# First layer of a two-layer tower: another order of turns, scores and pixel work, and the distances' column term from bfloat16 products of three exact parts

**Profile.** The page is one execution under the profiler, slowest core; times in us unless marked ns, Lnnn a source line. Parts: engine busy times, 40 slices in busy tenths (PEclk is TensorE's granted clock), DMA queues, the critical chain, the costliest instruction groups (busy, mean ns, idle before and its releaser), DMA issues. The chain is left out here.

```text
span 1578.2 us, 30453 instructions
## 1 busy us (share of the span) xinstructions
PE 1386.9 (88%) x9020; PEld 1196.2 (76%) x9020; DVE 1039.9 (66%) x3999; ACT 885.2 (56%) x2030; POOL 527.0 (33%) x558
## 2 busy tenths in 40 slices
PE   2799989989984888788888869997999999999998
PEld 2698889888984566555666547775999999999997
DVE  0566665667565887879877577422777777777776
ACT  2467766657653476776667769511444444444443
POOL 0111220222122155333552410002556555655563
PEclk9999999989876899999999989997999999999999
DMA  5303321331014514331332244573111111111110
GB/s 170 140 1 144 129 73 70 135 115 41 21 42 117 175 47 115 94 98 40 113 94 62 62 121 124 153 240 122 32 46 34 41 45 44 36 40 45 45 35 15
DMA packets 171402, 130.68 MB, mean 83 GB/s; under 512 B 10325, under 2 KB 166276, under 8 KB 168628
## 3 DMA queue, kind: packets, MB, share of 16 engines
q1 hardware_dynamic: 171316, 129.70, 27.3%
HBM read 96.87 MB, written 32.81 MB: 82 GB/s over the span
## 5 line engine op out<-in xcount | busy, mean ns | idle before, releaser
L1833 PE MATMUL ps_f<-f_xnT_parts,l_wide 128*128 128x384 f32 x891 | 180.1, 346 | 1.6 <-DVE f_h L2059 1.6
L1821 POOL TENSOR_TENSOR f_lexp<-f_consts,f_lsub 128x24 f32<-128x24 f32 x33 | 137.8, 4177 | 90.2 <-DVE f_lsub L2009 90.2
L1833 PEld LDWEIGHTS ps_f<-f_xnT_parts,l_wide 128*128 128x128 f32 x891 | 151.3, 188 | 1.8 <-issue 1.8
L1050 POOL TENSOR_TENSOR expert_rows_parts<-expert_rows,expert_rows_parts 98x512 fp32r<-98x512 f32 x64 | 82.1, 1284 | 199.5 <-ACT expert_rows_parts L1228 199.5
L433 PE MATMUL ps_tokens<-pixelsT,patch_wT 112*128 112x224 f32 (+1 forms) x560 | 137.7, 400 | 10.0 <-ACT pixelsT L565 6.1
L433 PEld LDWEIGHTS ps_tokens<-pixelsT,patch_wT 112*128 112x128 f32 (+1 forms) x560 | 117.5, 217 | 15.5 <-ACT pixelsT L565 7.8
L1919 ACT ACTIVATE f_gate<-ps_f 128x384 f32<-128x384 f32 x132 | 65.0, 492 | 104.3 <-PE ps_f L1833 103.2
L1093 PE MATMUL ps_e_ring<-expert_hidden,e_w 128*128 128x392 f32 x256 | 102.4, 530 | 21.4 <-ACT expert_hidden L1210 20.9
L386 POOL TENSOR_TENSOR ln_var_eps<-ln_meanvar,ln_eps 99x4 f32<-99x4 f32 x64 | 13.3, 208 | 299.9 <-DVE ln_meanvar L721 298.8
L1843 PE MATMUL ps_f<-l_down,f_hidden 128*128 128x128 f32 x792 | 110.2, 283 | 0.0
L1110 PE MATMUL ps_e_ring<-expert_rows_parts,onehot 98*99 98x256 f32 x512 | 75.2, 293 | 33.0 <-ACT expert_rows L1223 14.9
(11 more groups left out here) (211 smaller groups left out, 3547.3 us busy)
## 6 DMA issues: line engine op xcount, KB each, us to landing
pixels<-in_x SPq DMA_DIRECT2D x24, 1200.5 KB
toeplitz<-scratch_apad SPq DMA_DIRECT2D x128, 153.1 KB
wanted_tokens<-scratch_slots SPq DMA_DIRECT2D x16, 606.4 KB
scratch_h<-front_rows SPq DMA_DIRECT2D x8, 792.0 KB
scratch_xn<-xn SPq DMA_DIRECT2D x8, 792.0 KB
xn_rows<-scratch_xn SPq DMA_DIRECT2D x8, 792.0 KB
h_rows<-scratch_h SPq DMA_DIRECT2D x8, 792.0 KB
front_rows<-scratch_xs SPq DMA_DIRECT2D x16, 396.0 KB
```

Source lines behind the costliest of these rows:

```text
L1050: nc.gpsimd.tensor_tensor(vp[:, b % 2, :, 1, :], vr_[:, b % 2, :, :], vp[:, b % 2, :, 0, :].bitcast(F32), ALU.subtract).then_inc(vlr, 1)
L1821: nc.gpsimd.tensor_tensor(lexp[:, :, :].rearrange("p j e -> p (j e)"), cons[:, 2, :], lsub[:, :, :].rearrange("p j e -> p (j e)"), ALU.pow ...
L1833: x = nc.tensor.matmul(psum(s)[:, 0:COL], w["wide"][:, a, c], xnp[:, b, :], start=p == 0, stop=p == 2)
```

**Old kernel.**

| what | value |
|---|---|
| median of 3 executions | 1575.24 us (1574.97 to 1579.73) |
| the profiled execution, its own time | 1580.28 us |
| its span in the profile | 1578.2 us |
| TensorE busy in the span | 1386.9 us, 88% |
| VectorE, ScalarE, GpSimd busy | 1039.9, 885.2, 527.0 us |
| mean granted TensorE clock | 0.941 of full speed |

**Computes.**

```python
def _L0_tok_ref(img, W, b, token, pos):          # 64 images, 3x196x196, 196 patches of 588 values
    patches = img.reshape(Bn, C, N_P, P, N_P, P)
    patches = patches.transpose(0, 2, 4, 1, 3, 5).reshape(Bn, N_P * N_P, IN_DIM)
    tokens = jnp.einsum('bsd,hd->bsh', patches, W) + b
    cls = jnp.broadcast_to(token[None, :, :], (Bn, 1, HID))
    return jnp.concatenate([cls, tokens], axis=1) + pos
def _L0_attn_ref(x):                              # x is (64, 197, 128)
    sq = jnp.sum(x * x, axis=-1)
    dots = jnp.einsum('bse,bte->bst', x, x)
    dist2 = sq[:, :, None] + sq[:, None, :] - 2.0 * dots
    dist2 = jnp.maximum(dist2, 0.0)
    K = jnp.exp(-GAMMA * dist2)                   # GAMMA = 1.0
    attn = jax.nn.softmax(K, axis=-1)
    return jnp.einsum('bst,bte->bse', attn, x)
h = _L0_tok_ref(...)
h = h + _L0_attn_ref(_layernorm(h, axis=-1))
h = h + _L0_ffn_ref(_layernorm(h, axis=-1), ...)  # its router scores are computed in the same stage
...                                               # second layer
```

**Patch.** The column term of the distances is no longer a product of -0.5 with the squared, turned rows. GpSimd splits minus half of the squared norm of every token into three parts that are bfloat16 values, TensorE turns them beside the last "turn", ScalarE copies the turned rows as bfloat16, and two bfloat16 products per half image against a mask of zeros and ones add the three parts. ScalarE's four Square passes per group go. The masks are built once by GpSimd ahead of the first pixel transposes, which wait for them. "dots" waits for all four turns instead of its own. M(g+1, 0) moves ahead of the last "scores" turn, T(g+1, 1) behind the first "turn", and the last "turn" behind the pixel work f[2]; ScalarE's order follows.

```diff
--- before.py
+++ after.py
@@ -263,14 +263,18 @@
         h = l.sb("h", [TP, GI, 2, D])
         xn = l.sb("xn", [TP, GI, 2, D])
         xnT = l.sb("xnT", [D, GI, SP])
-        sqT = l.sb("xnT_sq", [D, GI, SP])
+        part = l.sb("neg_half_sq_parts", [TP, 2, 3, GI])
+        rest = l.sb("neg_half_sq_rest", [TP, GI, 2])
+        round16 = l.sb("neg_half_sq_bf16", [TP, 2, GI, 2], BF16)
+        cols = l.sb("neg_half_sq_rows", [6 * GI, TP], BF16)
+        whichf = l.sb("image_mask_fp32", [6 * GI, 2, GI, TP])
+        which = l.sb("image_mask", [6 * GI, 2, GI, TP], BF16)
         dist = l.sb("neg_half_dist", [TP, GI, 2, SP])
         wgt = l.sb("attn_weights", [TP, GI, 2, SP])
         h1 = front[0:TP, 0:GI * 2 * D].rearrange("p (b q d) -> p b q d", b=GI, q=2)
         xn1 = l.sb("xn1", [TP, GI, 2, D])
         xn1T = l.sb("xn1T", [D, GI, SP])
         wg = l.sb("router_w", [D, E0])
-        nhalf = l.sb("minus_half", [D, TP])
         st = l.sb("ln_stats", [TP, 8, 4, 6])
         mv = l.sb("ln_meanvar", [TP, 8, 4, 2])
         rstd = l.sb("ln_rstd", [TP, 8, 4])
@@ -303,6 +307,7 @@
         score_done, sqr, cutr = l.sem("score_done"), l.sem("sq_ready"), l.sem("cut_ready")
         mvr, rsr, epsr, pgo = l.sem("meanvar_ready"), l.sem("rstd_ready"), l.sem("vareps_ready"), l.sem("p1_powers")
         held, sv, shr = l.sem("p1_dve_held"), l.sem("p1_softmax"), l.sem("shift_ready")
+        partr = l.sem("parts_ready")
 
 
 
@@ -369,7 +374,13 @@
 
             @block.gpsimd
             def _(pool):
-                nc.gpsimd.memset(nhalf[:, :], -0.5).then_inc(cst, 1)
+                nc.gpsimd.memset(whichf[:, :, :, :], 0.0).then_inc(cst, 1)
+                for i in range(6):
+                    pool.wait_ge(cst, i + 2)
+                    nc.gpsimd.affine_select(out=whichf[:, i // 3, :, :], in_=whichf[:, i // 3, :, :], compare_op=ALU.not_equal, fill=1.0,
+                                            base=-GI * i, pattern=[[-1, GI], [0, TP]], channel_multiplier=1).then_inc(cst, 1)
+                pool.wait_ge(cst, 8)
+                nc.gpsimd.tensor_copy(which[:, :, :, :], whichf[:, :, :, :]).then_inc(cst, 1)
                 nc.gpsimd.memset(h0T[:, :, SP - 1:SP], 0.0).then_inc(cst, 1)
                 nc.gpsimd.memset(wgt[:, :, :, SP - 1:SP], 1.0).then_inc(cst, 1)
                 nc.gpsimd.memset(mhalf[:, :], -0.5).then_inc(pgo, 1)
@@ -392,9 +403,27 @@
                         pool.wait_ge(shr, 8 * g + 2 * k + 1)
                         nc.gpsimd.tensor_tensor(shift[:, k, :], nmean[:, k, :], rstd[:, j, :], ALU.mult).then_inc(shr, 1)
 
+                def three_parts(g):
+
+                    turn = lambda x: x.rearrange("p b q -> p q b")
+                    zeros = zerot[:, 0:2].unsqueeze(1).broadcast_to([TP, GI, 2])
+                    pool.wait_ge(sqr, 4 * g + 4)
+                    nc.gpsimd.tensor_tensor(round16[:, 0, :, :], nhsq[:, :, :], zeros, ALU.add).then_inc(partr, 1)
+                    pool.wait_ge(partr, 6 * g + 1)
+                    nc.gpsimd.tensor_tensor(rest[:, :, :], nhsq[:, :, :], round16[:, 0, :, :], ALU.subtract).then_inc(partr, 1)
+                    pool.wait_ge(partr, 6 * g + 2)
+                    nc.gpsimd.tensor_tensor(round16[:, 1, :, :], rest[:, :, :], zeros, ALU.add).then_inc(partr, 1)
+                    if not (isinstance(g, int) and g == 0):
+                        pool.wait_ge(xtr, 4 * g)
+                    nc.gpsimd.tensor_tensor(part[:, :, 0, :], turn(round16[:, 0, :, :]), turn(zeros), ALU.add).then_inc(partr, 1)
+                    pool.wait_ge(partr, 6 * g + 3)
+                    nc.gpsimd.tensor_tensor(part[:, :, 1, :], turn(round16[:, 1, :, :]), turn(zeros), ALU.add).then_inc(partr, 1)
+                    nc.gpsimd.tensor_tensor(part[:, :, 2, :], turn(rest[:, :, :]), turn(round16[:, 1, :, :]), ALU.subtract).then_inc(partr, 1)
+
                 coefficient_root(nc, pool, co, 0)
                 for k in range(4):
                     rstds(0, k, True)
+                three_parts(0)
                 coefficient_root(nc, pool, co, 1)
                 coefficient_root(nc, pool, co, 2)
                 rstds(0, 0, False)
@@ -404,6 +433,7 @@
                 with pool.Fori(1, NG) as g:
                     for k in range(4):
                         rstds(g, k, True)
+                    three_parts(g)
                     for k in range(4):
                         rstds(g, k, False)
 
@@ -447,20 +477,25 @@
 
                     take(pe, g, f"{use}{k}")
                     pe.wait_ge(ready, 4 * group + k + 1)
+                    if use == "turn" and k == 3:
+                        pe.wait_ge(partr, 6 * g + 6)
                     for i in range(2):
                         for q in range(2):
                             o = i * SP + q * TP
                             x = nc.tensor.transpose(slot(f"{use}{k}")[:, o:o + TP], src[:, 2 * k + i, q, :], ident[0:TP, 0:TP])
+                    if use == "turn" and k == 3:
+                        x = nc.tensor.transpose(slot("turn3")[0:6 * GI, 2 * SP:2 * SP + TP], part[:, :, :, :].rearrange("p q a b -> p (q a b)"), ident[0:TP, 0:TP])
                     x.then_inc(full, 1)
 
                 def dots(g, b):
 
                     take(pe, g, f"dots{b}")
-                    pe.wait_ge(xtr, 4 * g + b // 2 + 1)
+                    pe.wait_ge(xtr, 4 * g + 4)
                     for q in range(2):
                         o = slot(f"dots{b}")[0:TP, q * SP:(q + 1) * SP]
                         nc.tensor.matmul(o, xnT[:, b, q * TP:(q + 1) * TP], xnT[:, b, :], start=True, stop=False)
-                        x = nc.tensor.matmul(o, nhalf[:, :], sqT[:, b, :], start=False, stop=True)
+                        for i in range(2):
+                            x = nc.tensor.matmul(o[:, i * TP:(i + 1) * TP], which[:, i, b, :], cols[:, :], start=False, stop=i == 1)
                     x.then_inc(full, 1)
 
                 def mix(g, k):
@@ -496,19 +531,25 @@
                         tokens_rows(g, k)
                     f[0]()
                     if later:
-                        scores(g)
+                        for k in range(3):
+                            turn(xn1, xn1r, g, g - 1, k, "scores")
                     else:
                         coefficient_turn(nc, pe, co, ident, pL, 0)
-                    f[1]()
+                    if more:
+                        M(g + 1, 0)
+                    if later:
+                        turn(xn1, xn1r, g, g - 1, 3, "scores")
                     turn(xn, xnr, g, g, 0, "turn")
+                    if more:
+                        T(g + 1, 1)
                     turn(xn, xnr, g, g, 1, "turn")
                     if later:
                         logits(g - 1)
                     turn(xn, xnr, g, g, 2, "turn")
-                    turn(xn, xnr, g, g, 3, "turn")
                     if not later:
                         coefficient_layer(nc, pe, co, pL, 0)
                     f[2]()
+                    turn(xn, xnr, g, g, 3, "turn")
                     dots(g, 0)
                     dots(g, 1)
                     if not later:
@@ -539,7 +580,7 @@
                     if not later:
                         coefficient_layer(nc, pe, co, pL, 3)
 
-                pe.wait_ge(cst, 4)
+                pe.wait_ge(cst, 11)
                 pe.wait_ge(wg_in, 16)
                 for jp in range(JP):
                     T(0, jp)
@@ -583,8 +624,10 @@
                 def turned(g, k):
                     filled(act, g, f"turn{k}")
                     o = xnT[:, 2 * k:2 * k + 2, :].rearrange("p i n -> p (i n)")
-                    nc.scalar.copy(o, slot(f"turn{k}")[:, 0:2 * SP])
-                    nc.scalar.activation(sqT[:, 2 * k:2 * k + 2, :].rearrange("p i n -> p (i n)"), slot(f"turn{k}")[:, 0:2 * SP], ACT.Square).then_inc(xtr, 1)
+                    x = nc.scalar.copy(o, slot(f"turn{k}")[:, 0:2 * SP])
+                    if k == 3:
+                        x = nc.scalar.copy(cols[:, :], slot("turn3")[0:6 * GI, 2 * SP:2 * SP + TP])
+                    x.then_inc(xtr, 1)
 
                 def weights(g, b):
 
@@ -623,19 +666,23 @@
                     take_rows(g, 3)
                     if more:
                         pixels(g + 1, 0)
+                    if later:
+                        normalise(g - 1, 3)
+                        turned1(g, 0)
+                        turned1(g, 1)
+                    else:
+                        coefficient_copy(nc, act, co, pL, 0)
                     if more:
                         cut_pair(g + 1, 1, 1 - par, half + par)
                     if later:
-                        normalise(g - 1, 3)
-                    if later:
-                        for k in range(4):
-                            turned1(g, k)
-                    else:
-                        coefficient_copy(nc, act, co, pL, 0)
+                        turned1(g, 2)
+                        turned1(g, 3)
+                    turned(g, 0)
```

(7 more changed lines are left out.)

**Predicted.** TensorE was taken to bound distances to group end, latencies between ScalarE, VectorE and TensorE the head; -26 - 7 + 9 + 9 = -15 us, with shorter slow-clock stretches -18: 1557 us, 8 in 10 between 1542 and 1573.

**Outcome.** Change in run time: +4.2%.

The changed kernel takes 1642.78 us (median of 4, 1636.4 to 1643.51) against 1575.11 us for the kernel before in the same comparison (1572.11 to 1579.73): a ratio of 1.0418, 95% interval 1.0381 to 1.0455. It is slower by some 67 us. The profiled spans are 1640.2 and 1578.2 us, the mean granted clocks 0.924 and 0.941. The profiled execution of the kernel before (1580.28 us) was one of its slower ones: of 19 later executions the median was 1572.11 us, mostly at clocks of 0.946 to 0.950.

What follows compares the result with a forecast made beforehand.

Steps and rivals of the forecast that it cites:

- The step that failed: In the distances, two bfloat16 products at 0.10 us replace a 0.34 us float product, saving 26 us in seven groups.
- The strongest way to slower: In the distances, float weight loads don't hide behind short bfloat16 products: about 1590 us; slower at all had chance 0.07.
- The masks were to delay the first pixel transpose: At the start, GpSimd's mask building takes an estimated 11 us and the first pixel transpose waits: about +9 us.
- The last turn directly ahead of the distances: Ahead of each group's distances, two exposed ScalarE copies cost about 1.2 us per group: +9 us.
- M was to fill a hole of 3.1 us: Ahead of the last scores turn, M(g+1, 0) gains about 2 us where pixel copies are ready: about -7 us in all.
- For the last group nothing was counted: In the last group, without pixel work, ScalarE's exponentials bind soon, so no saving was counted.

**Why the prediction was wrong.**

The forecast was 1557 us, faster; the kernel took 1642.78 us, 4.2% slower than the kernel before. (A half image is 99 of the 198 columns of an image; the first layer has 128 of them, in 8 groups.)

**The main cause.** The new bfloat16 products run over 48 rows of the array and alternate with float products over 128 rows. At every change between the two, TensorE loads no weights ahead: a load that ran beside the product before now starts only when that product is over. A half image costs 0.73 us where the two float products cost 0.67 us. With the 48 rows padded with zeros to 128, nothing else changed, it costs 0.47 us, and the kernel takes 1579.6 in place of 1642.78 us. So 63 of the 67 us hang on the number of rows (57 us by the ratios to the kernel before, 1.0418 and 1.0055, which come from two comparisons). It is not the data type: in float over 48 rows the kernel took 1692.59 us with the same late loads, and in bfloat16 over 65 rows 1582.46 us without them.

The Trainium skill, page "TensorEngine Tiling (Array Packing)", section Key Properties, says that changing the tiling mode drains TensorE, and the page lists modes of 128 and of 64 rows. The late load (0.26 us idle ahead of each pair over 48 rows, 0.17 us ahead of the second layer's products over 64 rows, none at 65) agrees with that; the kernel's code asks for no tiling, and no run here shows what the hardware does inside.

**How 63 us come from the rows.** The late loads themselves are 0.26 us x 128 half images = 33 us. The rest is the clock. Time at 1.2 GHz is 2 x (1 - mean clock) x span: 186 us before, 249 us with the change, 186 us with 128 rows. Work runs at half speed there (pixel work M of 2.06 us takes 4.10 us), so by this estimate 249 - 186 us at 1.2 GHz cost about 32 us, and 33 + 32 = 65 us is what was measured within two. The last group shows it without any pixel work: with 48 rows it has a mean clock of 0.64 and lasts 64.4 us, with 128 rows 0.73 and 56.4 us, as before the change (0.73, 56.5 us), although the same wait of 0.80 us precedes the distances in both padded and unpadded form. In a group with pixel work the same wait of 2.12 us was followed by 10 us at a clock of 0.52 with 48 rows, and with 128 rows by 29.5 us at a mean clock of 0.95, an estimated 3 us of them slow.

**Step by step.** (A turn is the transpose of the normalised rows of two images for attention; M is the product of the cut pixels with the patch weights.)

- The step that failed: two bfloat16 products were to cost 0.10 us where a float one costs 0.34, which saves 26 us. They cost 0.39 us in the kernel as written, more than the product that they replace. The saving is there only with more rows: at 128 rows the pair costs 0.47 - 0.335 = 0.14 us and TensorE's busy time in the eight groups falls from 389.6 to 366.6 us, 23 us. Why it is 0.04 us more than the estimate is not shown.
- The strongest way to slower was that float loads would not hide behind the short bfloat16 products, so that each pair would cost as much as the product that it replaces: about 1590 us. The pair did cost that much and the loads did not hide, but not because the products are short: with 128 rows they are as short, and the loads do hide. It was also priced too low, since it left out that the clock stays low with the 48-row products: 32 us.
- The masks were to delay the first pixel transpose by 9 us. It came 7.2 us later (36.76 against 29.57 us). Right; the estimate of 11 us for GpSimd's work was 9.1 us.
- The last turn directly ahead of the distances was to expose ScalarE's copies, 1.2 us per group. The wait was 2.12 us, 15.6 us in all against the 9 us counted. ScalarE has the copies of the third pixel step and a cut of 1.19 us ahead of them in its queue, which the estimate left out. This wait also cost clock: with the last turn ahead of the pixel work the kernel took 1611.11 us, 32 us less. Only 6.8 us of that are idle time, because the last turn then waits 8.2 us for GpSimd's parts; the larger part is busy time, and about 15 us of it slow clock by the estimate above (249 us at 1.2 GHz became 219). With 128 rows the same waits remained, the mean clock was 0.941, and moving the turn gained 5 us only (1579.6 to 1574.39), so the wait does most of this harm only together with the 48-row products; the two costs can't be added.
- M was to fill a hole of 3.1 us, which gains 7 us. The hole was filled, but VectorE's rows then came late for the next turns, and TensorE's idle time in the eight groups fell by 3.2 us only with the new order alone. It took 1572.05 us against 1572.11: no gain that can be measured.
- For the last group nothing was counted. It got 7.9 us longer (64.4 against 56.5 us).

**The sum.** Of the 62.0 us between the two profiled spans, 7.2 us are the masks, 0.06 x 128 = 7.7 us the dearer distances at full clock, 13.0 us more idle time of TensorE in the eight groups, and 31.5 us slow clock. That makes 59.4 us; 2.6 us are not assigned. The first three are read from the traces, the last is the estimate above. By place, 7.1 us lie ahead of the eight groups, 50.5 us in them and 4.4 us in stages that the change doesn't touch. The gap between the medians is wider, 67.7 us, since the profiled execution of the kernel before took 1580.28 us, where its median was 1575.11 us.

With the main cause taken away, by 128 rows, the change brought nothing: 1579.6 us against 1572.11, 0.4 to 0.7% slower. Between the profiled executions, 23 us of busy time saved were paid out again by 7.5 us of masks ahead of the first transpose and 13.4 us of idle time. Moving the last turn ahead of the pixel work as well gave 1574.39 us against 1572.11, no difference that can be measured, since the last turn then waits for GpSimd's parts (7.3 us).

What stays open is which of the things that differ between 48 and more rows (the gaps in the loads, or the fewer rows at work) keeps the clock low, and whether the second layer's late loads at 64 rows have the very same cause, since those products also lie on other partitions.

**What to carry to other kernels.**

Before a small product is put between large ones, look at its row count (the contraction), not only at its columns and data type: here products over 48 rows, and over 64, next to products over 128 rows kept the loads of weights from overlapping, and zeros up to 65 rows cost nothing on TensorE and gave back 60 us (1642.78 to 1582.46 us). Look at the weight-load timeline for idle gaps; the distance between starts alone doesn't say where a cheap product has lost its gain. And price a new wait or gap on TensorE twice, once by its length and once by the granted clock of what follows.

**What the runs showed of the hardware that was not expected.**

- Where products over 65, 98, 99, 112, 126 or 128 rows follow each other without a wait, in the mixtures seen here, the load mostly starts 0.04 to 0.19 us ahead of its product. At the changes between 48 rows and more it starts together with it: at full clock there were 0.26 us without a load ahead of each group of 48-row loads, in float and in bfloat16 alike. Between 64 and 128 rows it was the same, with 0.17 us.
- With 48-row products in the last group, TensorE had work all the time from 510.25 us on, and twelve half images ran at 1.2 GHz throughout, 1.24 us each. With 128 rows the same stretch began at 1.2 GHz too, 0.91 us each, and was back at 2.4 GHz after six to seven half images. Two stretches of about the same length, from just ahead of these distances on (changed kernel, then with 128 rows, which gets through more work in it):

```profile
509.50:526.00 16.50, 15.74 (x52) 8.62 (x53) 5.74 (x17) 7.52 (x28) 0.00 (x0) 0.50 0.00 1
```

```profile
455.00:472.00 17.00, 15.76 (x101) 13.71 (x101) 7.37 (x25) 8.90 (x33) 0.00 (x0) 0.71 0.00 1
```

In the first, TensorE is busy 15.74 of 16.50 us by the profile and the granted clock is 0.50 throughout; in the second it is busy 15.76 of 17.00 us and the mean clock is 0.71. The busy time of the products (the first figure) doesn't show that loads and products no longer overlap, but that of the loads (8.62 against 13.71 us) gives a hint.
